# Transposing the second half of the first pass's tiles by DMA in a linear-attention and feed-forward kernel

## The edit

Tiles 8 to 15 leave the TensorE transpose (`t1`) and the ACT copy (`cache`), and are transposed by `turn_a` as the later ones are. The transfer waits for the normalized tile; the waits for older readers of `xnt` stay for the second sequence alone. `k_feat` waits for the transfer; the waits on `a_xt` end at 8.

```diff
+TURN = 8
...
                 e.wait_ge(g_xn, g + 1)
-                e.wait_ge(p_q, t // 4 * 4 + 4)
-                e.wait_ge(p_k, t + 1 if t < 2 else g - 1)
+                if g >= NT:
+                    e.wait_ge(p_q, t // 4 * 4 + 4)
+                    e.wait_ge(p_k, t + 1 if t < 2 else g - 1)
                 e.dma_start_transpose(out=xnt3[:, :, t * 128:(t + 1) * 128], in_=xn_b[g % 3]
                                       ).then_inc(s_ta[g % 2], 16)
...
                 u = k_tile(T + 1)
-                if u is not None and u >= NT:
+                if u is not None and u >= TURN:
                     turn_a(u)
...
             def k_feat(g):
                 t = g % NT
-                if g < NT:
+                if g < TURN:
                     e.wait_ge(a_xt, g + 1)
                 else:
-                    e.wait_ge(s_ta[g % 2], 16 * (t // 2 + 1))
+                    e.wait_ge(s_ta[g % 2], 16 * ((g - TURN) // 2 + 1))
...
-                    e.wait_ge(a_xt, NT)
+                    e.wait_ge(a_xt, TURN)
...
                 if i < NT:
-                    e.wait_ge(a_xt, 4 * b + 4)
+                    e.wait_ge(a_xt, min(4 * b + 4, TURN))
...
-                if T < NT:
+                if T < TURN:
                     t1(T)
...
-                if T < NT:
+                if T < TURN:
                     cache(T)
```

## The program it belongs to

```python
n = layernorm(x)
q, k, v = n_h @ Wq[h], n_h @ Wk[h], n_h @ Wv[h]      # per head h
kv  = einsum('shd,she->hde', phi(k), v)              # sum over the sequence
z   = phi(k).sum(axis=sequence)
ctx = (phi(q) @ kv) / (phi(q) . z + 1e-6)
x   = x + layernorm(concat(ctx) @ Wo)
h   = layernorm(x) @ weight @ aux_weight1 @ aux_weight2
y   = x + layernorm(tanh(h + bias))
```

## The kernel as it stood

| what | value |
|---|---|
| median of 3 runs | 533.72 us (526.57 to 534.27) |
| profiled execution | 528.6 us, span of its slowest core 527.0 us |
| TensorE matmul, busy | 404.3 us (77%) |
| ACT, busy | 319.7 us (61%) |
| GpSimd, busy | 306.6 us (58%) |
| VectorE, busy | 273.4 us (52%) |
| copies of transposed tiles by ACT (line 852) | 16, median 1026 ns |
| DMA transposes into `xnt` | 16, from issue to landing 3.0 / 4.7 / 8.2 us (least, median, most) |

### Its profile

The page is one execution under the profiler, slowest core; times in us unless marked ns, Lnnn a source line. Parts: engine busy times, 40 slices in busy tenths (PEclk is TensorE's granted clock), DMA queues, the critical chain, the costliest instruction groups (busy, mean ns, idle before and its releaser), DMA issues.

```text
span 527.0 us, 9484 instructions; the slowest of 8 cores (516.9 to 527.0 us)
## 1 busy us (share of the span) xinstructions
PE 404.3 (77%) x2624; PEld 191.4 (36%) x2624; DVE 273.4 (52%) x325; ACT 319.7 (61%) x462; POOL 306.6 (58%) x522
## 2 busy tenths in 40 slices
PE   0535689988887776986597979969959959969861
PEld 0334355543443432432243434424424414424320
DVE  2344378895999544361753646643543551343221
ACT  1758468975765435775276667757756764444651
POOL 4577756863244446467775555654664674576653
PEclk9999999998999978997797989979979988989977
DMA  7999994457753769415946933843853852774332
GB/s 182 259 262 256 244 272 170 162 112 198 179 98 98 198 143 243 128 38 134 236 118 157 231 112 111 245 128 95 195 175 103 196 167 64 209 229 121 101 80 120
DMA packets 80420, 86.54 MB, mean 164 GB/s; under 512 B 55152, under 2 KB 63472, under 8 KB 80368
## 3 DMA queue, kind: packets, MB, share of 16 engines
q1 hardware_dynamic: 73392, 64.44, 46.5%
q10 hardware_dynamic: 4608, 16.78, 10.0%
q0 software_dynamic: 2368, 4.72, 6.3%
HBM read 60.88 MB, written 16.91 MB: 148 GB/s over the span
## 4 chain that ended last, share of the span: by engine, by line
PE 26%; issue 20%; DMA 17%; POOL 12%; DVE 12%; ACT 8%; SPq 2%; POOLq 1%; ACTq 1%; DVEq 0%
PE PS_H L487 10%; PE PS_A L487 9%; POOL r_s L380 5%; DMA first<-x 5%; DMA xn2t_b<-big_aq 4%; DVE big_aq L776 4%; PE PS_G L487 4%; POOL ve_s L378 3%; DMA xb_b<-wt 3%; ACT junk_b L930 3%; PE PS_K L487 2%; DVE kf_b L715 2%; DMA rden_scratch<-rden_r 2%; DVE qf_b L767 1%; ACT exq_b L880 1%
## 5 line engine op out<-in xcount | busy, mean ns | idle before, releaser
L487 PE MATMUL PS_H<-big_wt,xn2t_b 128*128 128x512 bf16 x432 | 104.2, 396 | 17.6 <-DMA xn2t_b<-big_aq 16.1
L380 POOL TENSOR_TENSOR r_s<-ve_s,pw_s 128x1 f32<-128x1 f32 x128 | 81.2, 634 | 19.0
L378 POOL TENSOR_SCALAR ve_s<-ss_s 128x1 f32<-128x1 f32 x96 | 29.2, 305 | 98.1 <-ACT junk_b L939 41.3
L776 DVE SCALAR_TENSOR_TENSOR big_aq<-PS_A,r_s,xb_b 128x1024 f32<-128x1024 f32 x24 | 30.6, 1275 | 87.1 <-POOL r_s L380 87.0
L487 PE MATMUL PS_A<-big_a,qf_b 128*128 128x512 bf16 x256 | 66.6, 420 | 11.1 <-DVE big_aq L776 7.3
L939 ACT ACTIVATE junk_b<-big_aq,nm_s 128x1024 bf16<-128x1024 f32 x32 | 36.8, 1151 | 60.5 <-DVE big_aq L776 60.4
L487 PEld LDWEIGHTS PS_H<-big_wt,xn2t_b 128*128 128x128 bf16 x432 | 42.8, 101 | 75.9 <-issue 32.5
L921 ACT ACTIVATE junk_b<-big_aq,nm_s 128x1024 bf16<-128x1024 f32 x32 | 36.9, 1152 | 37.2 <-POOL nm_s L411 37.2
L715 DVE SCALAR_TENSOR_TENSOR kf_b<-ex_b,kf_b 128x1024 bf16<-128x1024 bf16 x32 | 43.8, 1370 | 21.6 <-ACT ex_b L870 21.3
L783 DVE SCALAR_TENSOR_TENSOR big_aq<-big_aq,r_s 128x1024 f32<-128x1024 f32 x32 | 41.7, 1304 | 16.9 <-POOL big_aq L431 16.9
L723 DVE SCALAR_TENSOR_TENSOR qf_b<-exq_b,qf_b 128x1024 bf16<-128x1024 bf16 x32 | 47.6, 1488 | 4.0 <-ACT exq_b L880 4.0
(11 more groups left out here) (96 smaller groups left out, 691.0 us busy)
## 6 DMA issues: line engine op xcount, KB each, us to landing
first<-x ACTq DMA_DIRECT2D x32, 512.0 KB, 5.7
xb_b<-x SPq DMA_DIRECT2D x32, 512.0 KB, 5.3
y<-big_aq SPq DMA_DIRECT2D x32, 512.0 KB, 3.4
rdbc_b<-rden_scratch SPq DMA_DIRECT2D x16, 512.0 KB, 6.9
xb_b<-wt SPq DMA_DIRECT2D x8, 512.0 KB, 12.7
xb_b<-wo SPq DMA_DIRECT2D x8, 512.0 KB, 8.1
big_a<-a POOLq DMA_DIRECT2D x1, 2048.0 KB, 41.6
big_aq<-a POOLq DMA_DIRECT2D x1, 2048.0 KB, 74.5
```

The source lines that it names most:

```text
L378: small(e.tensor_scalar(ve, var, scale, float(EPS_LN), ALU.mult, ALU.add))
L380: return e.tensor_tensor(dst, ve, pw_s[:], ALU.pow)
L487: return e.matmul(out, lhsT, rhs, start=start, stop=stop, skip_group_check=True)
L776: e.scalar_tensor_tensor(x1_b[g % 5], ps_att(g)[:], r2_s[g % 2][:], xb_b[xb_index(g) % 3][:], ALU.mult, ALU.add).then_inc(v_x1, 1)
```

## Timing with the edit

New time over old: 1.0281, so slower.

The kernel became slower: 547.72 us median (544.48 to 560.96) against 534.0 us, a ratio of 1.0281 with a 95% interval of 1.0218 to 1.0345, or 13.7 us. The range of the prediction ended at 543. The highest time is of an execution that a lower clock on one die had disturbed; the ratio leaves it out.

The account below looks back on a forecast made before the run. TensorE was taken to bound slots 8 to 15, its chain nearly without a gap. Minus 3.8, plus about 2.7, 1.5 and 1, came to near plus 1.4 us: 535 us predicted, range 528 to 543.

Parts of the forecast that it names:

- tile 8's term: Slot 8: tile 8's transfer takes 7 to 10 us against 7.2 us of room, 0 to 3 us late, about plus 1.5 us.
- The latency term: Slots 13 to 15: key products wait for transfers of 5.4 to 6.8 us, 0.2 to 1.6 us late each, about plus 2.7.
- The gain: Slots 8 to 15: eight transposes of 0.47 us each leave TensorE's chain, about minus 3.8 us.
- The strongest way to slower: Crowded queues: every transfer takes 8 us or more, slots grow 1.5 to 2 us, near 547 us; slower by over 2%: 0.12.
- everything behind slot 16 merely shifts: Behind slot 16: the work is unchanged and only moves in time, with no term of its own in the sum.
- loads slowed by the transfers: Loads on the DMA engines: eight more transfers slow them, about plus 1 us.

## Review

### Why the prediction was wrong

**The main cause.** The kernel became 13.7 us slower, and most of it is one wait: the first transposing transfer, tile 8's, was issued while a 2 MB weight load on GpSimd's software queue still used half of the DMA engines' time. The transfer took 13.5 to 16.7 us over the cores and landed 0.9 to 1.0 us behind the last packet of that load on every one of them. TensorE stood idle 6.1 to 9.8 us for it, and tile 8 came 9.4 us later than before, of 12.9 us that were lost by tile 17. With that load cut to 256 KB the same transfer took 5.1 to 6.8 us, tile 8 came 0.2 us late, and 2.7 us were lost by tile 17. With tiles 8 to 11 left on TensorE, so that the first transfer is issued after the load has ended, the kernel was 3.2 us slower than the one before, a ratio of 1.0045 (1.0001 to 1.0088) where the whole change had 1.0281. With tiles 8 and 9 alone left on TensorE the end of the load still ran when tile 10's transfer was issued, a wait of 7.1 to 10.3 us came on tile 10, and the ratio was 1.0236. That transfer landed 2.4 to 9.2 us after the load's last packet, so its wait is not shown to be the load's alone.

**The step that failed: the size of tile 8's term.** I had seen that the DMA engines are saturated there and had put the transfer at 7 to 10 us, 0 to 3 us late, and 1.5 us into the sum. It cost 9.4 us. The estimate had nothing under it but how full the engines are; it left out how the queues share them. In the stretch where the three queues all had work, they shared them by the number of packets. The queues of the kernel after (packets, MB, share of 16 engines), first from 56 to 74 us, then from 66 to 68 us, then from 74 to 76 us:

```profile
q0 software_dynamic: 683, 1.37, 49.1%
...
q0 software_dynamic: 90, 0.18, 51.5%
q10 hardware_dynamic: 92, 0.36, 45.9%
q1 hardware_dynamic: 89, 0.03, 8.9%
...
DMA packets 1184, 0.72 MB, mean 361 GB/s; under 512 B 1072, under 2 KB 1072, under 8 KB 1184
...
q1 hardware_dynamic: 1184, 0.72, 115.6%
```

The first row is the weight load's half of the engines. From 66 to 68 us the transposing queue (q1) gets 89 packets, about as many as the weight load (q0, 90) and the loads of `x` (q10, 92). But its packets are small: the three rows give 0.3 KB a packet, against 2 KB and 3.9 KB. So it gets 0.03 MB where the others get 0.18 and 0.36. On core 0 of the same kernel, where the transfer ran earlier, the same three queues had 130, 131 and 126 packets from 62 to 65 us. Once the loads of `x` are through, the transposing queue gets more: 472 packets beside 79 of the weight load from 70 to 72 us. From 74 to 76 us the other queues have no work, and 1,072 packets under 512 B go through in 2 us. That is about one tile: on the pages of the profile such packets grew from 55,152 to 63,600 with eight tiles, 1,056 for each. The page "DMA: Bandwidth & Descriptors" of the Trainium skill, section "Queues, rings and completion order", says that a DMA engine goes round the queues that have work and takes one packet, of several descriptors, from each; the 90, 92 and 89 packets agree with it if the profile's packets are the same thing, which no run here shows. The even count is not found everywhere: beside tile 10's transfer, in the kernel with tiles 10 to 15 by DMA, the transposing queue had 719 packets and the loads of `x` 110 from 78 to 85 us.

**What stood in its own queue was the lesser part, as far as the runs show.** With three 512 KB loads of that queue cut to 32 KB each the transfer still took 11.2 to 13.6 us, with tile 9's packets beside it, and the kernel was at a ratio of 1.0181 (1.0130 to 1.0231).

**The wait costs a little more than its length.** In the stretch from 70 to 76 us, after TensorE had stood idle from 68.1 us on, the granted clock was 0.55 on the mean, most of the time the lower of its two levels, where the kernel before had 1.00. Tile 8's key product took 1.01 us in place of 0.61.

**The latency term was right in kind and size.** I had expected the products of tiles 13 to 15 to come 0.2 to 1.6 us late each. The starts of the key products (median over the cores) show that tiles 14 and 15 added 2.3 us, and with tiles 12 to 15 alone by DMA four tiles cost 5.0 us by tile 17 and 3.2 us in the end. The transfers of tiles 11 to 15 took 3.0 to 7.2 us over the cores; those of tiles 16 and 17 had taken 4.99 and 6.38 us in the kernel before.

**The gain was mostly not got.** I had booked 3.8 us for the transposes that leave TensorE. It appears where a slot waits for nothing: with the weight load cut, tile 9's slot took 4.58 us with the change and 5.03 without. Where a product waits for its transfer, the time that was saved is spent in waiting.

**The strongest way to slower had the time and not the mechanism.** I had named 547 us, by transfers of 8 us and more for every tile. It was one wait, for a transfer of about 15 us. Tile 9's took 10.1 to 13.2 us, but TensorE did not wait for it, and those of tiles 10 to 15 took 3.0 to 7.2 us.

**What stays open.** With the weight load cut, the change still costs 7.2 us between the medians, some 2 to 10 as I estimate from the two ratios to the kernel before (1.0036 to 1.0148 and 0.9925 to 1.0033). In the profiled executions the two kernels with the cut load lie 2.7 us apart at tile 17, 3.7 at tile 26 and 10.9 at tile 27 (medians over the cores), so most of it comes up in one slot of the second pass, told of below. I had held that everything behind slot 16 merely shifts; it did not, as the whole change lies 12.9 us behind at tile 17 and 19 at tile 27. In one execution of each kernel that slot took 12 us or more on 6 of the 16 cores of the two kernels without the change, and on 37 of the 48 cores of the six that transpose tiles of the first sequence by DMA. So the change seems to make the long case more frequent; why was not tried. The 1 us that I had booked for loads slowed by the transfers was not measured by itself, and what held tile 10's transfer after the weight load had ended is open too.

### What to carry to other kernels

Before a transpose is moved to the DMA engines, look at what else is on them at the time of the first such transfer, queue by queue and in packets: beside a bulk load with large packets, a transfer with small packets took 13.5 to 16.7 us here, where it took 5.1 to 6.8 with that load cut. The start of such transfers then belongs behind the end of the bulk load, and a median length from a quiet stretch is no estimate for a crowded one. What a transposing transfer took off TensorE came back here as latency where the time from the written tile to its use was 5.2 us, so it wants a longer lead than that; these transfers took up to 7.2 us where no bulk load ran.

### What the runs showed of the hardware

The issue itself can take long: tile 9's transfer was issued behind the unfinished one of tile 8, and its instruction held the sync engine's queue for 6.31 us (4.8 to 8.2 over the cores), where one usually takes 1.2. A staging load that stood behind it in program order was issued that much later. An unfinished transfer ahead is not enough for this: with tiles 10 to 15 by DMA, tile 11's was issued 5.5 to 8.7 us before tile 10's had landed, and its instruction took 1.2 to 3.5 us.

One slot of the second pass is short on some cores and long on others. From ACT's read of tile 26's key product to that of tile 27's it took 9.4 to 9.8 us on some cores and 12.3 to 15.6 on the others in the kernel before (four of eight), and 9.2 to 19.3 in the kernel after (six of eight at 12 or more). In the chain of waits of the kernel after, a transposing transfer of the feed-forward input ends the wait there:

```profile
211.18 11.38 DMA xn2t_b<-big_aq
```

It was issued behind two broadcast loads on the same queue. Later slots give part of it back, since in the profiled executions the kernel after lags by 19 us at tile 27 and by 15 us at the end of the span (medians over the cores).
